# Second layer of a fused attention and expert network as one block of steps from tables, with a key range for each tile, and its adapters folded earlier

**Profiler page.** One profiled execution on the slowest core, in us unless ns is written; L12 is line 12 of the kernel. 1 busy time (PEld: TensorE's weight loads), 2 busy tenths in 40 slices (PEclk: granted clock), 3 DMA queues, 4 the chain that ended last, 5 costly groups with the idle time before them and its releaser, 6 DMA issues. The chain is left out here.

```text
span 628.3 us, 9932 instructions; the slowest of 8 cores (621.1 to 628.3 us)
## 1 busy us (share of the span) xinstructions
PE 541.9 (86%) x3292; PEld 468.4 (75%) x3292; DVE 365.9 (58%) x1015; ACT 307.2 (49%) x771; POOL 246.7 (39%) x301
## 2 busy tenths in 40 slices
PE   1758999999989899897889749999999679789994
PEld 1756898888878787886778649999999634567772
DVE  4586776666666867767574427555555425245541
ACT  3555676664775756847553414443443201214451
POOL 1125577244584665764630102233233224213330
PEclk9998999999999999999899979999999969559998
DMA  6371000202002011010010148955654090000000
GB/s 201 91 177 50 2 2 2 84 1 84 2 2 83 2 41 45 1 34 2 2 34 1 34 128 291 299 181 184 198 174 155 3 271 16 2 1 1 0 2 14
DMA packets 21921, 45.44 MB, mean 72 GB/s; under 512 B 2423, under 2 KB 14079, under 8 KB 21871
## 3 DMA queue, kind: packets, MB, share of 16 engines
q1 hardware_dynamic: 21871, 44.81, 23.6%
HBM read 44.59 MB, written 0.22 MB: 71 GB/s over the span
## 5 line engine op out<-in xcount | busy, mean ns | idle before, releaser
L1633 PE MATMUL e_psU<-e_xt,e_w_raw 128*128 128x212 f32 x448 | 90.2, 346 | 1.7 <-DMA e_w_raw<-in_w_experts 1.7
L1633 PEld LDWEIGHTS e_psU<-e_xt,e_w_raw 128*128 128x128 f32 x448 | 78.8, 192 | 1.9 <-DMA e_w_raw<-in_w_experts 1.8
L878 ACT ACTIVATE l_pr<-l_pr,l_nm 120x964 f32<-120x964 f32 (+4 forms) x56 | 56.0, 1001 | 39.3 <-DVE l_nm L1033 39.3
L1802 POOL TENSOR_TENSOR e_gl<-e_gf,e_gh 128x212 fp32r<-128x212 f32 x56 | 35.8, 640 | 91.6 <-ACT e_gh L1691 91.6
L886 ACT ACTIVATE l_pth<-l_psP 128x480 fp32r<-128x480 f32 (+2 forms) x104 | 50.7, 535 | 39.3 <-PE l_psP L740 38.9
L1039 DVE TENSOR_TENSOR l_ptl<-l_psP,l_pth 128x480 fp32r<-128x480 f32 (+2 forms) x104 | 59.7, 613 | 9.8 <-ACT l_pth L886 9.3
L63 PE MATMUL l_psS<-l_kh,l_qh 128*120 128x512 f32 (+4 forms) x104 | 43.8, 421 | 22.0 <-DVE l_nm L1033 22.0
L63 PE MATMUL l_psO<-l_pth,l_vh 128*128 128x240 f32 (+1 forms) x192 | 57.0, 297 | 1.9 <-DVE l_ptl L1039 1.9
L1033 DVE CUSTOM_DVE_ANT_0 l_pr<-l_psS,g_mask 120x964 f32<-120x964 f32 (+3 forms) x48 | 55.1, 1148 | 4.7 <-PE l_psS L65 4.6
L63 PE MATMUL l_psJ<-l_wh,l_xh 128*128 128x256 f32 (+2 forms) x148 | 49.9, 337 | 7.9 <-ACT l_vraw L846 6.8
L64 PE MATMUL l_psO<-l_ptl,l_vh 128*128 128x240 f32 (+1 forms) x192 | 53.5, 279 | 0.0
(11 more groups left out here) (231 smaller groups left out, 1417.2 us busy)
## 6 DMA issues: line engine op xcount, KB each, us to landing
e_w_raw<-in_w_experts SPq DMA_DIRECT2D x28, 768.0 KB, 5.3
kvc_w_raw<-in_w_experts SPq DMA_DIRECT2D x4, 768.0 KB, 13.0
c_raw<-in_w_qkv_c SPq DMA_DIRECT2D x5, 512.0 KB, 7.0
l_wraw<-in_w_qkv_b SPq DMA_DIRECT2D x4, 512.0 KB, 6.6
l_woraw<-in_w_o_b SPq DMA_DIRECT2D x4, 512.0 KB, 5.4
l_wraw<-in_w_qkv_a SPq DMA_DIRECT2D x4, 512.0 KB, 5.9
l_woraw<-in_w_o_a SPq DMA_DIRECT2D x4, 512.0 KB, 3.4
l_pr<-in_x SPq DMA_DIRECT2D x2, 512.0 KB, 3.5
```

Source lines behind the costliest of these rows:

```text
L878: act.activation(x, x, ACT.Exp, scale=-1.0, bias=nm[0:r, c:c + 1], accum_out=rs[0:r, s:s + 1]).then_inc(probs, 1)
L1633: mm = pe.matmul(psU[n % NU][:, j * NS:(j + 1) * NS], W.raw[:, i % W.ring, c:c + P], xt[:, k, :], start=k == 0, stop=k == KT - 1)
L1802: pool.tensor_tensor(gl[:, n % G4, :], gf[:, n % G4, :], gh[:, n % G4, :].bitcast(F32), ALU.subtract).then_inc(g_lo, 1)
```

**Old kernel.**

| | us |
|---|---|
| median of 3 runs | 629.62 (629.58 to 632.77) |
| the profiled execution, its own time | 630.13 |
| its span, slowest core (core 6) | 628.3 |
| PE busy (TensorE matmul) | 541.9 |
| DVE busy (VectorE) | 365.9 |
| ACT busy (ScalarE) | 307.2 |
| POOL busy (GpSimd) | 246.7 |

**Task.**

```python
    def _L1_attn_ref(x, wq, wk, wv, wo):
        import jax, jax.numpy as jnp
        import numpy as np
        DIM = 256
        N_HEAD = 16
        N_KV_HEAD = 4
        DQK = 128
        DV = DIM // N_HEAD
        N_REP = N_HEAD // N_KV_HEAD
        WIN = 64
        FRONT = 32
        SEQ = 512
        THETA = 10000.0

...
        def build_mask(seq_len, window, front):
            i = jnp.arange(seq_len)[:, None]
            j = jnp.arange(seq_len)[None, :]
            band = (j <= i) & (j > i - window)
            front_ok = (j < front) & (j <= i - window)
            allowed = band | front_ok
            return jnp.where(allowed, 0.0, -jnp.inf).astype(jnp.float32)
        B, S, _ = x.shape
        q = (x @ wq).reshape(B, S, N_HEAD, DQK)
        k = (x @ wk).reshape(B, S, N_KV_HEAD, DQK)
        v = (x @ wv).reshape(B, S, N_KV_HEAD, DV)
        cos, sin = rope_cos_sin(S, DQK)
        q = apply_rope(q, cos, sin)
        k = apply_rope(k, cos, sin)
        q = q.transpose(0, 2, 1, 3)
        k = k.transpose(0, 2, 1, 3)
        v = v.transpose(0, 2, 1, 3)
        k = jnp.repeat(k, N_REP, axis=1)
        v = jnp.repeat(v, N_REP, axis=1)
        mask = build_mask(S, WIN, FRONT)
        scores = jnp.einsum('bhqd,bhkd->bhqk', q, k) / np.sqrt(DQK).astype(np.float32)
        scores = scores + mask[None, None, :, :]
        attn = jax.nn.softmax(scores, axis=-1)
        out = jnp.einsum('bhqk,bhkd->bhqd', attn, v)
        out = out.transpose(0, 2, 1, 3).reshape(B, S, N_HEAD * DV)
        return out @ wo

    def _L1_ffn_ref(x, gate_weight, gate_lora_A, gate_lora_B, gate_up_proj, down_proj, gup_lora_A, gup_lora_B, down_lora_A, down_lora_B):
        import jax, jax.numpy as jnp
        import numpy as np
        TOP_K = 2
        SCALING = 2.0
        B, S, H = x.shape
        xf = x.reshape(-1, H)
        gate_delta = SCALING * (gate_lora_B @ gate_lora_A)
        router_logits = xf @ gate_weight.T + xf @ gate_delta.T
        probs = jax.nn.softmax(router_logits.astype(jnp.float32), axis=-1)
        routing_weights, selected = jax.lax.top_k(probs, TOP_K)
        routing_weights = routing_weights / routing_weights.sum(-1, keepdims=True)
        routing_weights = routing_weights.astype(xf.dtype)
        gup = jnp.einsum('th,eho->teo', xf, gate_up_proj)
        gup = gup + SCALING * jnp.einsum('ter,eor->teo', jnp.einsum('th,erh->ter', xf, gup_lora_A), gup_lora_B)
        gates, h = jnp.split(gup, 2, axis=-1)
        h = jax.nn.silu(gates) * h
        out = jnp.einsum('tei,eih->teh', h, down_proj)
        out = out + SCALING * jnp.einsum('ter,ehr->teh', jnp.einsum('tei,eri->ter', h, down_lora_A), down_lora_B)
        out_sel = jnp.take_along_axis(out, selected[:, :, None], axis=1)
        y = jnp.einsum('tkh,tk->th', out_sel, routing_weights)
        return y.reshape(B, S, H)
    x = L0_attn_x
    xn = _layernorm(x, axis=-1)
    s = _L0_attn_ref(xn, L0_attn_w_qkv, L0_attn_w_o, L0_attn_qn_g, L0_attn_qn_b, L0_attn_kn_g, L0_attn_kn_b)
    g = _silu(_L0_ffn_ref(xn, L0_ffn_ln_w, L0_ffn_ff_ln_w, L0_ffn_wq, L0_ffn_wk, L0_ffn_wv, L0_ffn_wo, L0_ffn_gate_w, L0_ffn_w1, L0_ffn_w3, L0_ffn_w2))
    x = x + s * g
    xn = _layernorm(x, axis=-1)
    s = _L1_attn_ref(xn, L1_attn_wq, L1_attn_wk, L1_attn_wv, L1_attn_wo)
    g = _silu(_L1_ffn_ref(xn, L1_ffn_gate_weight, L1_ffn_gate_lora_A, L1_ffn_gate_lora_B, L1_ffn_gate_up_proj, L1_ffn_down_proj, L1_ffn_gup_lora_A, L1_ffn_gup_lora_B, L1_ffn_down_lora_A, L1_ffn_down_lora_B))
    x = x + s * g
    return x
```

**Patch.** The two blocks of the second layer become one function, `layer1`, whose engines walk one list of steps (from -10 on); tables say at which step a projection round, its transposes, an expert's products and the rest happen. Each attention tile takes only its own keys: 62, 92 or 122 for the early body tiles, 96 window keys and 32 front keys for the late ones, 32 for the front tile; the values of the late windows lie in sets of their own. The values product is made for each tile. The adapters are folded in steps 24 to 54 of the first layer's expert stage, with a high and a low part in rows 0, 32 and 64 of one operand, which has 80 rows; that stage has three banks for up-projections in place of four, and the bank that it gives up holds the fold. The second layer's expert weights (8 pieces), its projections (8 pieces in place of 5), the adapters, the output projection and the masks are loaded there as well. The output projection is made in two parts.

```diff
+    def load_block(self, sp, e):
+
+        i, b = divmod(e, self.GB)
+        c = slice(b * self.BLOCK, (b + 1) * self.BLOCK)
+        sp.dma_start(self.raw[:, i, c], self.w[i, :, c]).then_inc(self.block_in, 16)
 
...
+def layer1(nc, G, a, C, L, out):
+
     tiles = [(g, i) for g in range(HKV) for i in (*range(HQ), "front", *range(HQ, QT))]
     S_ = len(tiles)
     PERG = QT + 1
-    half_of = [2 * (s // PERG) + (s % PERG >= HQ) for s in range(S_)]
+    half_of = [2 * (s // PERG) + (s % PERG > HQ) for s in range(S_)]
     last_of = {h: s for s, h in enumerate(half_of)}
     ends = {s: h for h, s in last_of.items()}
     NHALF = 2 * HKV
     COLS = FROWS + HALF
-    NSC, NPR, LAG = 2, 6, 3
-    FRONT_KEYS = KEYS[0][1]
-    PW = FROWS + NY * HALF
-    EVERY = 3
-    FOLD, ADD, UP = (0, 1), (0, 1), 3
-    TANH, GATE, DOWN, TAKE = 4, 4, 5, 6
-    LOGITS, SHIFT, ROUTE = 1, 2, 4
-    END = max(S_ + LAG + 2, EVERY * (E - 1) + TAKE + 1)
-    BLOCK = ExpertWeights.BLOCK
+    NPR, LAG = 6, 5
+    UP_AT = (-6, -4, 0, 4, 8, 12, 16, 19)
+    GATE_AT = (-5, -3, 0, 5, 9, 13, 16, 19)
+    DOWN_AT = (-4, -2, 3, 6, 10, 14, 18, 22)
+    TAKE_AT = (-3, -1, 3, 7, 11, 14, 20, 23)
+    rounds = [("k", 0), ("k", 1)] + [(g, t) for g in range(HKV) for t in range(2)]
+    ROUND_AT = [-8, -7, -6, -4, 3, 6, 10, 14, 18, 21]
+    TURN_AT = [-6, -5, -4, -2, 5, 10, 12, 17, 20, 24]
+    round_at = {s: r for r, s in enumerate(ROUND_AT)}
+    turn_at = {s: r for r, s in enumerate(TURN_AT)}
+    VALUES_AT, LOGITS, SHIFT, ROUTE = -4, -8, -7, -6
+    FIRST = -10
+    END = max(S_ + LAG + 2, TAKE_AT[-1] + 1)
+    W, BLOCK = L["W"], ExpertWeights.BLOCK
     UPC = KT * 2 * P
-    W = L["W"]
-    FOLDED = ((0, UPC), (UPC, BLOCK))
-
-    def expert_at(offset, s):
-        e, j = divmod(s - offset, EVERY)
-        return e if j == 0 and 0 <= e < E else None
+    SETS = 1 + HQ
+    NX = len(SLOTS)
+
+    def expert_at(table, s):
+        return table.index(s) if s in table else None
 
     def is_front(s):
         return tiles[s][1] == "front"
@@ -1264,43 +1071,103 @@
     def rows_of(s):
         return FROWS if is_front(s) else ROWS
 
-    def main(y):
-
-        return FROWS + y * HALF
-
-    with Scope(nc, name) as S:
-        pr = S.sb("pr", [P, NPR, NS])
-        pt = S.sb("pt", [P, 2, PW])
+    def is_late(s):
+        return not is_front(s) and tiles[s][1] >= HQ
+
+    def keys_of(s):
+
+        return FRONT if is_front(s) else P if is_late(s) else FRONT + (tiles[s][1] + 1) * QB
+
+    def window_start(i):
+
+        return FRONT + (i + 1) * QB - LATE
+
+    def columns_of(s):
+
+        if is_front(s):
+            return slice(0, FROWS)
+        c = FROWS + (tiles[s][1] % HQ) * ROWS
+        return slice(c, c + ROWS)
+
+    def value_set(s):
+        return tiles[s][1] - HQ + 1 if is_late(s) else 0
+
+    def rows_in_round(r):
+        kind, t = rounds[r]
+        return KEYS[t][1] if kind == "k" else SLOTS[t][1]
+
+    def round_needed(s):
+
+        g, i = tiles[s]
+        return 3 + 2 * g + (1 if is_late(s) else 0)
+
+    fills = []
+    for s in range(FIRST, END):
+        if s in turn_at:
+            fills.append(("heads", turn_at[s]))
+        if 0 <= s - LAG < S_:
+            fills.append(("probs", s - LAG))
+    fill = {f: i for i, f in enumerate(fills)}
+
+    with Scope(nc, "l1") as S:
...
+            def multiply(r):
+                kind, t = rounds[r]
+                n, c = rows_in_round(r), 0 if kind == "k" else 2 + kind
+                o = KEYS[t][0] if kind == "k" else SLOTS[t][0]
+                if r == 0:
+                    pe.wait_ge(C["in"], 16 * C["pieces"])
+                    pe.wait_ge(x_out, NX)
+                else:
+                    pe.wait_ge(halves, r)
+                for k in range(KT):
+                    mm = pe.matmul(psJ[0:n, 0:GW], xf[:, k, o:o + n], C["raw"][:, k, CHUNKS[c]], start=k == 0, stop=k == KT - 1)
+                mm.then_inc(product, 1)
+
+            def values_of_sets():
+
+                for j in range(SETS):
+                    o = 0 if j == 0 else window_start(HQ + j - 1)
+                    m = SLOTS[0][1] if j == 0 else LATE
+                    for k in range(KT):
+                        mm = pe.matmul(value_bank(j), xf[:, k, o:o + m], C["raw"][:, k, CHUNKS[1]], start=k == 0, stop=k == KT - 1)
+                mm.then_inc(v_mm, 1)
+
+            def turn_heads(r):
+                n = rows_in_round(r)
+                pe.wait_ge(summed, r + 1)
+                wait_turn_bank(pe, fill["heads", r])
+                for h in range(REP):
+                    mm = pe.transpose(psP[fill["heads", r] % 2][:, h * n:(h + 1) * n], m1[0:n, r % 2, h * D:(h + 1) * D], G["ident"][0:n, 0:n])
+                mm.then_inc(h_turned, 1)
+
             def score(s):
                 g, i = tiles[s]
-                r = rows_of(s)
                 c = slice(QT * ROWS, GQ) if is_front(s) else slice(i * ROWS, (i + 1) * ROWS)
-                if s >= NSC:
-                    pe.wait_ge(negmax, s - NSC + 1)
-                n = FRONT_KEYS if is_front(s) else NS
-                pe.matmul(psS[s % NSC][0:r, 0:n], B["q"][:, g, c], B["k"][:, g, 0:n], start=True, stop=True).then_inc(scores, 1)
+                pe.wait_ge(d_out, round_needed(s))
+                if s >= 2:
+                    pe.wait_ge(negmax, s - 1)
+                dst = scores_bank(s)
+                if is_late(s):
+                    w = window_start(i)
+                    pe.matmul(dst[:, 0:LATE], q[:, g, c], k_[:, g, w:w + LATE], start=True, stop=True)
+                    mm = pe.matmul(dst[:, LATE:P], q[:, g, c], k_[:, g, 0:FRONT], start=True, stop=True)
+                else:
+                    mm = pe.matmul(dst, q[:, g, c], k_[:, g, 0:keys_of(s)], start=True, stop=True)
+                mm.then_inc(scores, 1)
 
             def turn(s):
-                r = rows_of(s)
+                r, n = rows_of(s), keys_of(s)
                 pe.wait_ge(shares, s + 1)
-                if s >= 2:
-                    pe.wait_ge(pt_out, s - 1)
-                for y, (k, n) in enumerate(KEYS[0:1] if is_front(s) else KEYS):
-                    mm = pe.transpose(psP[s % 2][0:n, y * r:(y + 1) * r], pr[0:r, s % NPR, k:k + n], G["ident"][0:r, 0:r])
-                mm.then_inc(turned, 1)
-
-            def values(h):
-                half, s = h % 2, last_of[h]
+                wait_turn_bank(pe, fill["probs", s])
+                pe.transpose(turn_bank(s), pr[0:r, s % NPR, 0:n], G["ident"][0:r, 0:r]).then_inc(turned, 1)
+
+            def values(s):
+                h, n = half_of[s], keys_of(s)
                 pe.wait_ge(pt_out, s + 1)
+                if s == 0:
+                    pe.wait_ge(v_out, 3)
                 if h:
                     pe.wait_ge(o_out, h)
-                for y, (_, n) in enumerate(KEYS):
-                    lo = 0 if half == 1 and y == 0 else FROWS
-                    c = 0 if lo == 0 else main(y)
-                    v2 = B["v2"][0:n, y, :, :].rearrange("p g d -> p (g d)")
-                    mm = pe.matmul(psO[:, lo:COLS], v2, pt[0:n, half, c:c + COLS - lo], start=y == 0, stop=y == NY - 1)
-                mm.then_inc(pv, 1)
+                v = v2[0:n, value_set(s), :, :].rearrange("p g d -> p (g d)")
+                pe.matmul(psO[:, columns_of(s)], v, pt[0:n, s % 3, 0:rows_of(s)], start=True, stop=True).then_inc(pv, 1)
 
...
+            def project(t):
+
+                o, n = SLOTS[t]
+                pe.wait_ge(o_out, NHALF - 1 + t)
+                if t == 0:
+                    pe.wait_ge(L["wo_in"], 16)
+                    pe.wait_ge(mul_s, E)
+                else:
+                    pe.wait_ge(y_out, E)
+                for h in range(REP):
+                    mm = pe.matmul(x_bank(t)[0:n, 0:HID], of[:, h, o:o + n], L["wo"][:, h, :], start=h == 0, stop=h == REP - 1)
+                mm.then_inc(heads, 1)
+
+            for t in range(NX):
+                turn_x(t)
+            for s in range(FIRST, END):
+                if s in round_at:
+                    multiply(round_at[s])
+                if s == LOGITS:
+                    route_logits()
+                if s < S_ and s >= 0:
                     score(s)
+                if s in turn_at:
+                    turn_heads(turn_at[s])
+                if s == VALUES_AT:
+                    values_of_sets()
                 if 0 <= s - LAG < S_:
                     turn(s - LAG)
-                for part in range(2):
-                    if expert_at(FOLD[part], s) is not None:
-                        fold(expert_at(FOLD[part], s), part)
-                if expert_at(UP, s) is not None:
-                    up(expert_at(UP, s))
-                if expert_at(DOWN, s) is not None:
-                    down(expert_at(DOWN, s))
-                if s - LAG - 1 in ends:
-                    values(ends[s - LAG - 1])
-                if s == LOGITS:
-                    route_logits()
-
-            pe.wait_ge(o_out, NHALF)
```

(196 more changed lines are left out.)

355 lines of the change are left out of this document (131 added, 224 removed).

**Forecast.** TensorE was taken to bound the second layer, twice idle and then clocked low. Sum: 629.6 - 25 (work) - 10 (boundary) - 1 (end) + 3 (fold products) + 3 (stalls) = 600 us, range 587 to 613.

**Outcome.** The kernel now needs 2.4% less time.

| | before | after |
|---|---|---|
| median time, us | 630.29 (629.58 to 632.77) | 615.47 (612.68 to 619.48) |
| ratio, 95% interval | | 0.976 (0.972 to 0.980) |
| profiled execution, its own time, us | 630.13 | 619.48 |
| mean span of the eight cores in it, us | 624.5 | 611.2 |

The changed kernel is faster by about 15 us, where 30 were forecast; 615.5 lies just outside the range of 587 to 613.

What follows compares the result with a forecast made beforehand.

Steps and rivals of the forecast that it cites:

- 25 of work: Second layer, TensorE at full clock: folds 13.4 us, values about 5.5, scores about 4, a second transpose per tile 2.5.
- Folds, 13.4 us off TensorE in the second layer: Second layer: adapter folds, 1.06 and 0.62 us an expert, eight times 1.68, leave TensorE, 13.4 us.
- Key ranges: Second layer's tiles, TensorE: values about 5.5 us less, scores about 4 over 28 tiles, second transposes 2.5.
- One block boundary less: Second layer: 5 us of idle and most of the second low-clock stretch go; 10 us counted, as the new prologue has gaps.
- The end of the layer, 1 us: End of the second layer: the last projection in two parts and the early tanh give 1 us.
- Folds in the expert stage: First layer's expert stage: 24 fold products cost TensorE about 3 us; VectorE's about 20 us and one bank less stall it 3.
- the unlikely slower case: Expert stage stalled by nearly all VectorE's 20 us, weight traffic delays 10 us, prologue at half clock: about 641 us; slower, chance 0.02.
- the stalls (3): First layer's expert stage: VectorE's added work, with one up-projection bank less, stalls TensorE 3 us more.

**Why the prediction was wrong.**

The direction was right and the size was not: 15 us came (630.3 to 615.5 us) where 30 were forecast. The main cause of the gain is the second layer, which became 32.0 us shorter (123.6 to 91.6 us, mean of eight cores), and the largest single part of it is that its adapters are no longer folded there: with the folds alone left out of the kernel before, the time fell by 13.5 us, from 630.5 to 617.0. The main cause of the miss is the first layer's expert stage and its start, forecast at 6 us more and measured at 17.7 (5.8 before the first transpose, 0.5 less up to the first up-projection, 12.4 from there to the last down-projection). The second layer was forecast 36 us shorter (25 of work, 10 at the boundary, 1 at the end), 4 more than came.

- **Folds, 13.4 us off TensorE in the second layer: right.** TensorE's records hold 13.2 us of them at full clock, and leaving them out of the kernel before brought 13.5 us.
- **Key ranges (each tile scores only the keys that its mask lets through), 12 us off TensorE: too large, and not all of it reaches the end.** Scores, transposes and values fell from 27.6 to 19.7 us, by 8; the transposes' 2.5 us came (2.4), the scores gave 2.9 of 4 and the values 2.5 of 5.5. The term took a score at 0.2 us for 62 to 128 keys, but a late tile needs two products of 0.19 and 0.16 us, together as long as the 0.36 us of the single product over 212 keys; only the early and front tiles gained. The values, 28 narrow products of 0.21 us at best, took 8.7 us where 5.7 were counted. And with every body tile of the kernel before cut to 106 keys, 10.4 us less of TensorE work gave about 7 us of time: the rest went to idle time (2.4 us) and to half clock (1.2).
- **One block boundary less, with its idle time and its half clock, 10 us: in keeping with the rows, not shown apart.** TensorE's idle time in the layer fell from 22.1 to 15.3 us and what it lost to half clock from 13.0 to 8.1, 11.7 us together. But the two blocks were not merged alone, and leaving out the folds alone had already cut the loss to half clock by 3.3 us (and added 4.0 of idle time). That loss is also not fixed: with the adapter loads left out, five cores of one execution lost 1.8 us to half clock in the layer, which took them 87 us, and two lost 11.5 in a layer of 94.
- **The end of the layer, 1 us: about right.** From VectorE's last operation to the last instruction it is 3.9 us in place of 5.6. The first part of the result is ready and stored earlier, which would explain it; this was not tried.
- **Folds in the expert stage, 3 us of TensorE and 3 us of stalls through VectorE and the missing bank: the first right, the second nearly absent.** Steps 24 to 55 grew from 2.14 to 2.28 and 2.24 us, 3.7 us in all. VectorE did get 19 us of work, but in these steps TensorE waited for it only once on each core, for 0.5 us. Steps 16 to 24, with three banks in place of four and no folds yet, stayed at 2.14 us.
- **Clearing the adapter tile: the step that was not in the sum at all, 5.8 us.** GpSimd's clearing of 80 x 7168 elements lasts 6.07 us and began 0.08 us before two short VectorE scalings that the whole stage waits for; these took 6.39 us in place of 0.61. With the clearing moved behind them they took 0.61 again. Of the 5.8 us, 4.1 came back in the median of all cores' spans (610.0 to 605.9 us); for the slowest core the gain could not be settled better than 612.6 us against 615.5. The Trainium skill, SBUF — State Buffer, "Who interferes with whom", says that `tensor_scalar` can enter a two-port mode and that such an operation and a GpSimd operation exclude each other for a whole instruction; the trace agrees (0.61 to 6.39 us). It also says that an operation with two SBUF inputs is not held up by a GpSimd operation that only writes; the trace agrees there too, as in the kernel with the clearing moved, where it ran from 372.4 to 378.5 us on one core, a subtraction of two SBUF tiles began at 377.6 us and took its usual 0.69 us.
- **The adapter loads: named in the prediction only as part of the unlikely slower case ("more weight traffic", 10 us), and measured at 8.3 us.** Three copies of 448 KB, each into 16 partitions, took 18.3 us to land on the slowest core, and the DMA engines were busy throughout while only 189 GB/s moved. The weight groups behind them came late, ScalarE waited up to 8.0 us for one, and steps 4 to 12 took 3.1 to 3.2 us in place of 2.1. Without these loads the time fell from 615.5 to 607.2 us, though transfers of 384 KB over 128 partitions stood in their place. The sign stood in the profile of before: one such copy of 448 KB was issued there at 503.3 us (slowest core), its packets took 0.45 us each, and from 504 to 508 us the DMA engines were busy at 1.01 with 179 GB/s moving. The change makes three such copies, and puts them into a stage that lives on its weight loads. The Trainium skill, SBUF — State Buffer, "Door 1: The DMA port swizzle", has partitions 0 to 15 and 32 to 47 on the same four of 16 ports, and 64 to 79 on four others. By that rule each copy reaches four ports, and the first two the same four. The trace shows that the narrow copies are slow (packets of 3,584 bytes took 0.39 to 0.44 us in the mean of each core, packets of 3,072 bytes of loads into 128 partitions 0.12 to 0.13); it does not show the ports.

With both unforeseen costs removed together, the kernel took 602.6 us where the kernel before took 632.3, near the 30 us forecast; there too much for the keys (12 counted, about 7 in the time) and too much for the stalls (3) partly cancel, so that the agreement is partly luck and no proof of each term. What stays open: how the 32.0 us of the second layer divide. TensorE's records split them into 20.3 us less work at full clock, 6.8 less idle and 4.9 less lost to half clock. As tried one at a time in the kernel before, the folds are worth about 13.5 of them and the keys at most about 7 (that trial took 10.4 us of work off TensorE, the change 8). The rest was not tried: the two blocks were not merged alone, nor was the order of steps tried apart from the rest.

**What to carry to other kernels.**

Price what a change adds at the start of a stage by what it overlaps there, not by its own length: a clearing that nothing waits for can hold up the one short operation that everything waits for (5.8 us here), and loads into few partitions can hold up the wide loads queued behind them (8.3 us here). When products become narrower, take the price of a short product from a row; splitting one product of 212 columns into two of 96 and 32 brought nothing. Read where the time of a shortened stage goes in its idle time and its granted clock as well as in its work.

**What the runs showed of the hardware.**

- In the profile of the changed kernel a GpSimd clearing of 80 x 7168 elements (6.07 us) held two VectorE scalings of 0.61 us for its whole length (6.39 us). With the clearing moved behind them, a two-input VectorE subtraction ran beside it and kept its 0.69 us.
- Three loads of 448 KB into 16 partitions each had DMA engines busy at 1.01 with 189 GB/s moving; with loads of 384 KB into 128 partitions in their place 285 GB/s moved at 0.81.
- In one execution (the kernel without the adapter loads) the cores' granted clock differed over the same instructions: five cores stood at half clock for 8.6 us of the second layer, which took 87.1 us, and two for 29.2 us, which took 94.0.
- An f32 product of 32 columns took 0.16 us in the chain, one of 96 columns 0.19, one of 106 columns 0.20 and one of 212 columns 0.36.
